# A graph network step with a layer norm on each side: the linear bias moved into a product on TensorE, and a reordered end of the last stage

## The diff under test

The bias is loaded once as a row of one partition, and GpSimd writes a row of ones. For every block of the first term, TensorE adds the product of the two rows (one partition deep, 125 x 128) to the same accumulation, so that the stored term already holds the bias; VectorE's addition over 3,200 columns and the broadcast load are gone. At the end, the left-over dense products go two per tile (tiles 0 to 3) and not one per tile (tiles 0 to 6); `finish_dense` stands ahead of the last tile and no longer behind it; VectorE folds the five nodes' sums (`few`, now memory of its own) right behind the last tile, ahead of the norms, and takes the five nodes' statistics ahead of the norm of the chunk before.

```diff
--- before.py
+++ after.py
@@ -212,13 +212,14 @@
         assert A_H1 + 4 * N <= A_NODE and A_NODE + 4 * PAIRS <= 2 * (ADJ // 2) and 50304 > A_DST + 4 * PAIRS
         assert A_HI + 4 * PAIRS <= A_CD and A_CP + 2 * NP3 * PAIRS <= 138496 and A_BN + 1120 + 512 <= 2 * ADJ
         h_old = [carve(at, N, fp32, 4) for at in (0, A_H1, A_H2)]
+        linrow = carve(0, D, fp32, 4)
+        onesrow = carve(512, BLK, fp32, 4)
         srcI = carve(12544, TS, u32, 4)
         dl = carve(A_DL, TS, fp32, 4)
         nloD = carve(A_LO, PAIRS, fp32, 4)
         coefS = carve(A_CO, NB * DC, fp32, 4).rearrange("p (b t) -> p b t", b=NB)
         tyE = carve(A_TY, EC, fp32, 4)
         wE = carve(A_W, EC, fp32, 4)
-        linbB = carve(A_LB, D, fp32, 4)
         nodeD = carve(A_NODE, PAIRS, fp32, 4)
         dstD = carve(A_DST, PAIRS, fp32, 4)
         RAWD = (A_H2, after(A_H2, 4 * PAIRS), A_RAW2, A_RAW3)
@@ -248,6 +249,9 @@
         fst = carve(A_BN + 608, 16, fp32, 4)
         fstD = carve(A_BN + 672, 16, fp32, 4)
         idxg = carve(A_BN + 736, TPB, u32, 4)
+        few = carve(12000, NB * LNODES, fp32, 4).rearrange("p (b n) -> p b n", b=NB)
+        assert 12000 >= 11488 + 4 * P and 12000 + 4 * NB * LNODES <= 12544
+        fstL = carve(A_BN, 16, fp32, 4)
         iota_w = carve(11264, WN, fp32, 4)
         iota_b = arena[:, 11488 // 2:11488 // 2 + 2 * P]
         x1r = carve(0, NCHK * D, fp32, 4).rearrange("p (s d) -> p s d", s=NCHK)
@@ -349,10 +353,11 @@
         s_exp = sem("exp_ready")
         s_h = sem("h_ready")
         s_hs = sem("h_stored")
-        s_back = [sem(f"reloaded{r}") for r in range(6)]
-        s_xb = sem("x_plus_bias")
+        s_back = [sem(f"reloaded{r}") for r in range(5)]
         s_lin = sem("lin_ready")
         s_linI = sem("first_term_weights_ready")
+        s_row = sem("bias_row_loaded")
+        s_one = sem("row_of_ones_made")
         s_y0 = sem("first_term_ready")
         s_y0e = sem("first_term_copied")
         s_yd = sem("first_term_stored")
@@ -684,6 +689,8 @@
                 sp.dma_start(raws[a][0:TAILR - 1, 6, :], arr[BIG * P:E - LEFT].rearrange("(p e) -> p e", e=P)).then_inc(s_raw[a], 16)
                 sp.dma_start(raws[a][TAILR - 1:TAILR, 6, 0:LEFT], arr[E - LEFT:E].rearrange("(p e) -> p e", e=LEFT)).then_inc(s_raw[a], 16)
 
+            sp.wait_ge(s_idxs, 1)
+            sp.dma_start(linrow[0:1, :], lin_b.rearrange("(o d) -> o d", o=1)).then_inc(s_row, 16)
             sp.wait_ge(s_dinv, 1)
             sp.dma_start(dinv_d.rearrange("(b p k) -> p b k", p=P, k=BW), deg[:, :, :]).then_inc(s_dinvd, 16)
             sp.wait_ge(s_st, 1)
@@ -720,7 +727,6 @@
             sp.dma_start(dl[:, :], edge_d[0][:, 0:TS]).then_inc(s_back[0], 16)
             sp.dma_start(wE[:, 0:DC], edge_d[3][:, 0:DC]).then_inc(s_back[1], 16)
             sp.dma_start(tyE[:, 0:DC], edge_d[2][:, 0:DC]).then_inc(s_back[1], 16)
-            sp.dma_start(linbB[:, :], lin_b.rearrange("(o d) -> o d", o=1).broadcast_to([P, D])).then_inc(s_back[1], 16)
             for l in range(1, LAYERS):
                 sp.wait_ge(s_h, NCH * l)
                 if l == LAYERS - 1:
@@ -780,6 +786,7 @@
                 nc.gpsimd.iota(win[:, :, WUSE:WIN], pattern=[[BW * P, UB], [1, BW]], base=0, channel_multiplier=BW).then_inc(s_const, 1)
             edges_of = [a.rearrange("(n o) -> n o", o=1) for a in (dst, src)]
             pool.wait_ge(s_idxs, 1)
+            nc.gpsimd.memset(onesrow[0:1, :], 1.0).then_inc(s_one, 1)
             for b in range(UB):
                 nc.gpsimd.indirect_dma_start(out=swin[:, b, :], out_offset=None, in_=edges_of[0],
                                              in_offset=bass.IndirectOffsetOnAxis(ap=idx_s[:, b:b + 1], axis=0)).then_inc(s_swin[b], 16)
@@ -1008,7 +1015,7 @@
                 root_dense(DH - 1)
                 root(NCHK - 2)
                 act.wait_ge(s_fv, NCHK)
-                nc.scalar.activation(fst[0:LNODES, 8:9], fst[0:LNODES, 7:8], ACT.Sqrt, bias=epst[0:LNODES, 0:1]).then_inc(s_fs, 1)
+                nc.scalar.activation(fstL[0:LNODES, 8:9], fstL[0:LNODES, 7:8], ACT.Sqrt, bias=epst[0:LNODES, 0:1]).then_inc(s_fs, 1)
             with act.Else():
                 general_act(act)
 
@@ -1219,7 +1226,7 @@
             dve.wait_ge(s_adj, NGRP)
             link(V.tensor_reduce(excess[:, :], over[:, :], AX.X, ALU.max))
             dve.wait_ge(s_hs, 32)
-            dve.wait_ge(s_back[1], 48)
+            dve.wait_ge(s_back[1], 32)
             for c in range(NCH):
                 post(1, c)
                 if 1 <= c <= RELS // 2:
@@ -1244,11 +1251,10 @@
                     relation(2 * c - 2, True)
                     relation(2 * c - 1, True)
                 if c == RELS // 2 + 1:
-                    dve.wait_ge(s_back[4], 16)
-                    link(V.tensor_tensor(yt[0:BLK], yt[0:BLK], linbB[0:BLK, None, :].broadcast_to([BLK, NBLK, D]), ALU.add))
                     dve.wait_ge(s_cq, 3)
                     V.tensor_tensor(coefT, coefT, coefP[:, :, 0:NB, :], ALU.subtract).then_inc(s_cr, 1)
 
+            dve.wait_ge(s_back[4], 16)
             for t in range(NUB + 1):
                 if t < NUB:
                     b0, nb = blocks_of(t)[0], len(blocks_of(t))
@@ -1391,15 +1397,15 @@
                 def stats_last():
 
                     dve.wait_ge(s_fin, NCHK)
-                    yv = ystage[0:LNODES, 1, :]
+                    yv = gat[0:LNODES, 1, :]
                     link(V.tensor_tensor(yv, ps[0:LNODES, 7, 0:D], x1r[0:LNODES, NCHK - 1, :], ALU.add))
-                    link(V.bn_stats(fst[0:LNODES, 0:6], yv))
-                    V.bn_aggr(fst[0:LNODES, 6:8], fst[0:LNODES, 0:6]).then_inc(s_fv, 1)
+                    link(V.bn_stats(fstL[0:LNODES, 0:6], yv))
+                    V.bn_aggr(fstL[0:LNODES, 6:8], fstL[0:LNODES, 0:6]).then_inc(s_fv, 1)
 
                 def norm_last():
                     dve.wait_ge(s_fs, NCHK)
-                    link(V.reciprocal(fst[0:LNODES, 9:10], fst[0:LNODES, 8:9]))
-                    V.tensor_scalar(gat[0:LNODES, 0, :], ystage[0:LNODES, 1, :], fst[0:LNODES, 6:7], fst[0:LNODES, 9:10], ALU.subtract, ALU.mult).then_inc(s_y, 1)
+                    link(V.reciprocal(fstL[0:LNODES, 9:10], fstL[0:LNODES, 8:9]))
+                    V.tensor_scalar(gat[0:LNODES, 0, :], gat[0:LNODES, 1, :], fstL[0:LNODES, 6:7], fstL[0:LNODES, 9:10], ALU.subtract, ALU.mult).then_inc(s_y, 1)
 
                 def chunk(c, rank, following=TPB):
 
@@ -1449,15 +1455,14 @@
                 for q in range(1, -(-LTILES // BT)):
                     moving(C, q, False, min(BT, LTILES - BT * q))
                 ahead_of(C, 2)
+                link(V.tensor_tensor(few, accN[0][:, :, AT:AT + LNODES], carry[:, :, 0:LNODES], ALU.add))
                 stats_dense(DH - 1, 6)
-                stats(C - 1)
-                norm_dense(DH - 1, False)
-                few = aggf[:, :, 0:LNODES]
-                link(V.tensor_tensor(few, accN[0][:, :, AT:AT + LNODES], carry[:, :, 0:LNODES], ALU.add))
                 dve.wait_ge(s_mu, C * TB + -(-LTILES // BT))
                 V.tensor_tensor(few, accN[2][:, :, 0:LNODES], few, ALU.add).then_inc(s_af, 1)
+                norm_dense(DH - 1, False)
+                stats(C - 1, 3)
+                stats_last()
                 norm(C - 1, False)
-                stats_last()
                 norm_last()
             with dve.Else():
                 chain[0] = before
@@ -1564,10 +1569,13 @@
                     if j == 0:
                         pe.wait_ge(s_tot, 1)
                         pe.wait_ge(s_linI, 1)
+                        pe.wait_ge(s_row, 16)
+                        pe.wait_ge(s_one, 1)
                     else:
                         pe.wait_ge(s_y0e, j)
                     for q, s in enumerate(blocks_of(j)):
-                        last = T.matmul(ps[0:BLK, 7, D * q:D * (q + 1)], hT[:, BLK * s:BLK * (s + 1)], linI[:, :], start=True, stop=True)
+                        last = T.matmul(ps[0:BLK, 7, D * q:D * (q + 1)], hT[:, BLK * s:BLK * (s + 1)], linI[:, :], start=True, stop=False)
+                        last = T.matmul(ps[0:BLK, 7, D * q:D * (q + 1)], onesrow[0:1, :], linrow[0:1, :], start=False, stop=True)
                     last.then_inc(s_y0, 1)
             for c in range(1, NCH):
                 pairs = (GPC if c < NCH - 1 else LASTG) // 2
@@ -1748,16 +1756,16 @@
                 opened(2, NB * P)
                 for j in range(LTILES):
                     tile(C, j, LTILES)
-                    if j < DLEFT:
-                        dense(TPB - DJ + j, 0)
-                    if j == LTILES - 1:
+                    for k in range(2 * j, min(2 * j + 2, DLEFT)):
+                        dense(TPB - DJ + k, 0)
+                    if j == LTILES - 2:
+                        pe.wait_ge(s_dv, DH - 1)
                         finish_dense(DH - 1, 6)
-                        pe.wait_ge(s_af, C)
-                        pe.wait_ge(s_dv, DH - 1)
-                        finish(C - 1)
```

(4 more changed lines are left out.)

## What the kernel has to compute

```python
h_list = [x]
for l in range(3):
    hw = h_list[l] @ W[l].T
    agg = segment_sum(hw[src] * norm, dst)
    h_list.append(elu(agg + b[l]) + h_list[l])
y = concatenate(h_list, axis=1) @ lin_w.T + lin_b     # (3125, 512) @ (512, 128) + (128,)
x = layernorm(x + y)

W = einsum('rb,bio->rio', w_comp, bases)              # 8 types, 4 bases
agg = segment_sum(x[src] * weight, type * N + dst)    # (8, 3125, 128)
out = layernorm(x + einsum('rni,rio->no', agg, W))
```

## Where the time went without the edit

| | us |
|---|---|
| median of three runs | 1108.66 (1105.73 to 1110.65) |
| the profiled execution's own time | 1110.56 |
| its span in the profile | 1108.8 |
| TensorE busy | 1012.6 (91%) |
| VectorE busy | 801.3 (72%) |
| GpSimd busy | 509.3 (46%) |
| ScalarE busy | 445.0 (40%) |

### Its profile

One profiled execution on the slowest core, in us unless ns is written; L12 is line 12 of the kernel. 1 busy time (PEld: TensorE's weight loads), 2 busy tenths in 40 slices (PEclk: granted clock), 3 DMA queues, 4 the chain that ended last, 5 costly groups with the idle time before them and its releaser, 6 DMA issues.

```text
span 1108.8 us, 23479 instructions
## 1 busy us (share of the span) xinstructions
PE 1012.6 (91%) x9505; PEld 665.9 (60%) x9508; DVE 801.3 (72%) x1702; ACT 445.0 (40%) x1027; POOL 509.3 (46%) x542
## 2 busy tenths in 40 slices
PE   1777898889999999999399999999999999999997
PEld 1665565556644475448266666666666666666664
DVE  3689999898526764898786677677777777767753
ACT  0588898888400031004443233233233333333320
POOL 5044000000047700000377777777777777777773
PEclk9877999899999999999589999999999999999999
DMA  5162000000201010010522222222222222212221
GB/s 157 55 193 81 13 1 2 1 1 1 59 14 27 18 59 1 1 58 12 134 56 54 59 54 59 59 54 58 59 54 58 58 54 57 60 51 58 58 52 36
DMA packets 48801, 55.34 MB, mean 50 GB/s; under 512 B 15543, under 2 KB 39129, under 8 KB 48182
## 3 DMA queue, kind: packets, MB, share of 16 engines
q0 software_dynamic: 16240, 31.95, 11.1%
q1 hardware_dynamic: 32454, 21.87, 6.9%
HBM read 42.10 MB, written 8.49 MB: 46 GB/s over the span
## 4 chain that ended last, share of the span: by engine, by line
PE 68%; DVE 19%; issue 6%; SPq 2%; ACT 2%; DMA 2%; DVEq 1%; POOL 0%
PE ps L1684 22%; PE ps L1537 21%; PE ps L1663 11%; PE ps L1678 9%; DVE arena L1107 8%; SPq L681 2%; PE ps L1526 2%; DVE hT L1296 2%; DVE dinv_all L1336 2%; PE ps L1697 1%; PE ps L1691 1%; DVE u L1330 1%; PE ps L1484 1%; DMA dinv_col<-dinv_scratch 1%; DVE arena L1259 1%
## 5 line engine op out<-in xcount | busy, mean ns | idle before, releaser
L837 POOL DMA_INDIRECT arena<-x_scratch,arena x437 | 412.4, 944 | 165.6 <-issue 125.8
L1537 PE MATMUL ps<-arena,u 125*128 125x480 fp8e5 (+1 forms) x1575 | 361.4, 356 | 1.2 <-ACT arena L891 1.2
L972 ACT COPY arena<-ps 125x400 f32<-125x400 f32 x364 | 170.4, 527 | 354.4 <-PE ps L1678 325.7
L1684 PE MATMUL ps<-arena,u 125*128 125x448 f32 x650 | 297.8, 539 | 0.0
L1537 PEld LDWEIGHTS ps<-arena,u 125*128 125x128 bf16 x1575 | 153.1, 98 | 108.1 <-ACT arena L891 1.7
L1663 PE MATMUL ps<-hT,arena 128*128 128x160 f32 x874 | 200.0, 321 | 2.9 <-DVE hT L1296 2.5
L1107 DVE TENSOR_TENSOR arena<-arena 128x2048 bf16<-128x2048 bf16 (+2 forms) x158 | 188.7, 1253 | 16.6 <-PE ps L1526 13.5
L1663 PEld LDWEIGHTS ps<-hT,arena 128*128 128x128 f32 x874 | 144.2, 190 | 87.1 <-issue 74.4
L1526 PE MATMUL ps<-arena 128*128 128x125 bf16 x1256 | 150.4, 234 | 32.3 <-DVE arena L1107 30.5
L1678 PEld LDWEIGHTS ps<-dinv_all,u 64*128 64x128 bf16 x4368 | 109.3, 96 | 103.5 <-issue 82.8
L1526 PEld LDWEIGHTS ps<-arena 128*128 128x128 bf16 x1256 | 108.1, 105 | 85.9 <-DVE arena L1107 47.7
(11 more groups left out here) (187 smaller groups left out, 710.3 us busy)
## 6 DMA issues: line engine op xcount, KB each, us to landing
arena<-x_scratch,arena POOLq DMA_INDIRECT x437
arena<-hT SPq DMA_DIRECT2D x2, 1562.5 KB, 7.1
edge_scratch<-arena SPq DMA_DIRECT2D x5, 403.0 KB, 5.1
arena<-in_x_dram SPq DMA_DIRECT2D x1, 1562.5 KB
dinv_all<-dinv_scratch SPq DMA_DIRECT2D x1, 1562.5 KB, 8.2
h_scratch<-hT SPq DMA_DIRECT2D x1, 1562.5 KB, 6.7
first_term_scratch<-arena SPq DMA_DIRECT2D x1, 1562.5 KB
arena<-first_term_scratch SPq DMA_DIRECT2D x1, 1562.5 KB
```

The costliest lines, as they stand in the source:

```text
L837: nc.gpsimd.indirect_dma_start(out=gat[:, j, :], out_offset=None, in_=x1_d, in_offset=bass.IndirectOffsetOnAxis(ap=idxg[:, j:j + 1], axis= ...
L972: nc.scalar.copy(o, ps[0:BLK, octet_bank(k, w), 0:4 * ND].rearrange("p (i m) -> p m i", i=4)).then_inc(s_se, 1)
L1537: return T.matmul(ps[:, agg_bank(l, c), 0:CW[c]], u[0:BLK, s, k, :], region[:, s, 0:CW[c]], start=(first and s == 0 and k == 0), stop=(end ...
L1684: last = T.matmul(ps[:, 5, 0:NB * DN].rearrange("p (b n) -> p b n", b=NB), xb[0:BLK, s, :], sD[half][0:BLK].rearrange("p (b v) n -> p b v ...
```

## Measured

New time over old: 1.0064, so slower.

The changed kernel took 1117.15 us (median of 26 runs) against 1108.81 us for the kernel before (median of 26): the ratio is 1.0064, with a 95% interval of 1.0046 to 1.0083, so it is slower by 0.6%. One of the 26 runs took 2579.87 us; its cause was not found, and neither the ratio nor what follows rests on it. The profiled execution of the changed kernel took 1124.56 us, with a span of 1122.8 us, and is thus 7.4 us slower than its median: the trace shows where the time goes, and shows more of it than a usual run loses.

The account below looks back on a forecast made before the run. VectorE was taken to set the linear and first term's stages, the queue of stores the end. The terms -1.5 + 2.0 - 0.4 were summed to about zero, giving 1108.3 us, range 1103.5 to 1112.5.

Parts of the forecast that it names:

- -1.5 us in the linear stage: Linear stage: dropping VectorE's 3.49 us bias addition gains only 1.5 us, since TensorE ends the first group's fourth block at 512.58.
- +2.0 us in the first term's stage: First term's stage: of 13.6 us of added TensorE passes, 2 us reach the path.
- -0.4 us at the end: End of the kernel: some TensorE and VectorE waiting goes, but the queue of stores holds the last store; gain 0.4 us.
- The 13.6 us: First term's stage: estimated TensorE time of 50 more passes for 25 one-partition products, at a median 273 ns each.
- The slack of VectorE's codes: First term's stage: VectorE works one pair of one-hot codes ahead, hiding about one delay of about 2 us per group.
- The prediction's strongest way to the other side: First term's stage: half-clock products delay one-hot codes in five groups by 1.5 us each, none hidden; about 1114 us, chance 0.11.
- the 1.41 us of the dense rows' store: End of the kernel: the store ahead of the last one holds the queue for 1.41 us from 1104.20.

## Review

### Why the prediction was wrong

Forecast was no change: 1108.3 us, at most 1112.5, from three terms, -1.5 us in the linear stage, +2.0 us in the first term's stage and -0.4 us at the end. (They add up to +0.1 us on 1108.66, so 1108.8; the forecast stands 0.5 us below its own sum.) Measured were 1117.15 us, 0.64% above the kernel before.

- **Main cause.** The changed kernel is slower because its first term alternates, product by product, between operands of 128 partitions and of one partition, and TensorE loses time at every change. With the added products in full height (the same number, columns and accumulation, but 128 partitions, zeros in the bias row) the kernel took 1105.09 us, 0.9966 of the kernel before (0.9944 to 0.9989); as written it took 1.0064 (1.0046 to 1.0083). In full height a product followed the one before it after 0.22 us at full clock; alternating, after 0.41 us at full clock and after 0.72 us at half clock. With the one-partition products of a group put together, so that the height changes twice and not eight times, the kernel took 0.9971 (0.9945 to 0.9997).
- **The step that failed: the +2.0 us of the first term's stage.** With everything of the change but the added products the kernel took 0.9981 (0.9957 to 1.0005) of the kernel before; with them it took 1.0064. The term is thus about 9 us and not 2.0. The prediction priced 25 products of one partition at the 273 ns a pass of the passes that stand there, 13.6 us, and let 2 us of them reach the path. It put nothing down for what the new neighbour does to the old products: measured were 413 ns a pass for the new ones, and the old ones went from 273 to 418 ns. The 13.6 us were also misread, as 273 ns is the recorded length of a pass that overlaps the next: in full height two passes followed in 0.22 us, which makes 5.5 us for 25 products at full clock, and with 0.45 us at half clock 11 us (estimates from these rows). A change of height cost 0.19 us at full clock and 0.27 to 0.28 us at half clock; there are 50 of them, so about 10 to 14 us of TensorE beside the volume (an estimate). TensorEngine Tiling (Array Packing) of the Trainium skill, under Key Properties, says: "Mode switching requires drain", and means a change of tiling mode. The trace agrees in that the loss goes with the changes of height; whether an operand of one partition changes the mode is not shown by any run here. The section on LDWEIGHTS in TensorE: Matmul & The Clock Gate of the Trainium skill says that the time of a weight load follows its columns and not its contraction depth; the trace agrees, with shortest loads of 178 ns (one partition) and 183 ns (128). What changed is when the load starts: in full height 0.27 us ahead of the recorded end of the product before, in alternation 0.07 us ahead.
- **Where it reached the path.** Between two pairs of count products TensorE needed 9.05 us at half clock (70.88 to 79.93 us in the trace), and 6.6 to 7.3 us later, while VectorE's one-hot codes for a pair need 4.2 us: with the added products in full height the pairs start at 81.62, 85.80 and 89.97. VectorE's waits for the count products between 60 and 130 us went from 2.4 to 17.0 us, and its first step on the first convolution's sums came 15.15 us later in the profiled run. The slack of VectorE's codes, on which the prediction counted, hid the volume in the trace with full height, whose granted clock was 0.99 from 69.4 to 94 us: a pair with its eight products took TensorE 3.60 us there (69.43 to 73.03). With eight changes at 0.19 us it would be 5.1 us, more than 4.2. At half clock the slack is gone even without the changes: 9.05 us less eight times 0.27 us is 6.9 us (both estimates). The prediction's strongest way to the other side, added products at half clock that outrun the slack, at about 1114 us, had the place and the half clock right, priced only the volume, and was given 0.11.
- **The granted clock.** It had a part, and the runs bound it. From 60 to 100 us it was 0.59 on average in the changed kernel's trace, 0.84 in full height and 0.80 grouped and without the added products, but only 0.71 in the kernel before. Over whole runs the time follows the mean granted clock in every kernel: the changed one took 1108.19 us at 0.967 and 1121.65 us at 0.954. At 0.955 its five runs took 1117.05 to 1119.91 us and the three of the kernel before 1112.49 to 1113.47. Parallel straight lines through the runs of the six kernels (27 of the changed one, which were made apart from the others, 31 of the kernel before, ten of each other) fall by 8.0 us for each 0.01 that the clock is higher, and at 0.962 they stand at 1107.9 us before, 1113.2 changed, 1108.6 in full height, 1108.5 grouped, 1105.8 without the added products and 1107.7 with the order of the end alone (estimates, each good to 0.2 to 0.4 us). At equal mean clock, then, the changes of height cost 4.6 us, the volume 2.8 us, and the rest of the change gives back 2.1 us, which is 5.3 us slower than the kernel before; the rest of the 8.3 us measured goes with a lower clock. Full height gains nothing over the kernel before at equal clock: its 0.9966 comes with a higher clock. Whether the changes themselves kept the clock low was not tried.
- **The linear stage: right.** The prediction said that of the 3.49 us of the addition only 1.5 us come back, since TensorE ends the first group later. From the last step on the last full block of 480 columns to the first statistics it was 9.60 us before (504.58 to 514.18) and 8.14 us after (521.07 to 529.21): 1.46 us. VectorE then waits 0.64 us for TensorE. All three other kernels without the addition show 8.13 to 8.14 us.
- **The end: right in direction, too small.** 0.4 us was forecast, since the queue of stores would hold the end; 0.6 to 1.1 us was measured over five traces. The norm of the last full chunk did come no earlier, as predicted: its store starts 13.3 us behind the fold of that chunk's upper half in all six traces. The failed reading was the 1.41 us of the dense rows' store as its own cost: in every trace with the new order it took 0.33 us, and the last store starts 14.29 us behind that fold and not 15.62. Of these 1.33 us a part is lost again, as from the last store's start to the end of the span it was 2.9 us before and 3.1 to 3.6 us with the new order. Why the store had taken 1.41 us stays open.

### What to carry to other kernels

A small product that is laid between others is priced with its neighbours: look at the number of partitions of the operands on both sides, and where they differ, give the small one the full height with zeros, or put all small ones of a group together. Here full height turned a kernel of 1.0064 into one of 0.9966, at the same number of products; at equal mean clock that is worth 4.6 us, and the other part came with the clock. What an engine has in slack must be held against the pace of the new sequence at half clock, not against the sum of busy time. And where two kernels' runs differ in mean granted clock, they are also compared at equal clock before a small ratio is put down to the edit.

### What was not expected of the hardware

An fp32 product of 1 x 125 by 1 x 128 costs the same as one of 128 x 125 by 128 x 128 beside its like (four in a row are recorded with 1.14 us at full clock in either height), but in alternation each product took 0.19 us more at full clock (0.41 against 0.22 us) and 0.27 us more at half clock (0.72 against 0.45 us). The weight loads are as short as before (178 and 183 ns at the shortest); they start later, 0.07 us and no longer 0.27 us ahead of the recorded end of the product before.
